# Linear-attention stage: where VectorE works out a head's weight scale relative to its additions to x

### Which function is being tuned?

```python
qkv = silu(hidden @ qkv_w.T)             # per head: q, k, v
def step(kv, blk):
    cq, ck, cv = blk
    scores  = einsum('bhnd,bhmd->bhnm', cq, ck) * diag_decay
    intra   = einsum('bhnm,bhmd->bhnd', scores, cv)
    inter   = einsum('bhnd,bhde->bhne', cq * q_decay, kv)
    kv_next = kv * block_decay + einsum('bhnd,bhne->bhde', ck * k_decay, cv)
    return kv_next, intra + inter
...
xf = xf * rsqrt(mean(xf * xf, -1) + EPS)
return sigmoid(hidden @ gate_w.T) * (norm_w * xf) @ out_w.T
```

### Which lines change?

biggest(h + 1) and scale(h + 1) are called behind the loop with the four additions to x of their slots. The wait for TensorE's sum and the copy of it out of PSUM are split off from scale() as bound(), which stays where scale() was.

```diff
-            def scale(n):
-
+            def bound(n):
                 dve.wait_ge(sem("w_bound"), n + 1)
                 chain(dve.tensor_copy(w_sum[:, :], KVP[:, 3 * P:3 * P + 2]))
+
+            def scale(n):
+
                 apart(dve, sem("apart_dve"))
@@
             for t in FIRST_TILES[:2]:
                 normalise(t)
+            bound(0)
             scale(0)
@@
                     if has0 and g == 2:
-                        scale(h + 1)
+                        bound(h + 1)
                     dve.sem_inc(sem("kv_ready"), 1)
                     dve.wait_ge(sem("score_ps"), m + 1)
                     dve.tensor_tensor(sc[:, :].rearrange("p (c n) -> p c n", c=CH),
                                       TS[:, :].rearrange("p (c n) -> p c n", c=CH),
                                       dt_tab[:, 0, :].unsqueeze(1).to_broadcast([P, CH, P]), ALU.mult)\
                        .then_inc(sem("masked"), 1)
-                    if has0 and g == 1:
-                        biggest(h + 1)
@@
                         dve.tensor_tensor(x[:, tt, :], OUTP[c % 2][:, :], x[:, tt, :], ALU.add)\
                            .then_inc(sem("acc_done"), 1)
+                if has0 and g == 1:
+                    biggest(h + 1)
+                if has0 and g == 2:
+                    scale(h + 1)
```

### What does the profiler show before the change?

The page is one execution under the profiler, slowest core; times in us unless marked ns, Lnnn a source line. Parts: engine busy times, 40 slices in busy tenths (PEclk is TensorE's granted clock), DMA queues, the critical chain, the costliest instruction groups (busy, mean ns, idle before and its releaser), DMA issues.

```text
span 3764.8 us, 69427 instructions
## 1 busy us (share of the span) xinstructions
PE 3431.6 (91%) x22236; PEld 2186.6 (58%) x22236; DVE 2128.2 (57%) x3414; ACT 1524.8 (41%) x2674; POOL 1152.8 (31%) x1269
## 2 busy tenths in 40 slices
PE   6799999999999999999999999958679999999976
PEld 5577677677677677767767777646552222222224
DVE  4544454454444544454454454445777777777746
ACT  2322222232223223223222222223417877777864
POOL 2243333233233233233333323312452222222204
PEclk9899999999999999999999999979888999999998
DMA  1200000000000000000000000020000000000001
GB/s 68 75 16 17 26 18 17 26 18 16 27 18 15 28 18 15 28 18 15 28 18 15 22 24 15 16 76 1 1 5 13 13 14 12 11 13 12 13 4 45
DMA packets 33678, 80.16 MB, mean 21 GB/s; under 512 B 6032, under 2 KB 11856, under 8 KB 29104
## 3 DMA queue, kind: packets, MB, share of 16 engines
q1 hardware_dynamic: 33008, 77.00, 6.4%
q10 hardware_dynamic: 576, 2.10, 0.1%
HBM read 60.99 MB, written 8.39 MB: 18 GB/s over the span
## 4 chain that ended last, share of the span: by engine, by line
PE 73%; DVE 8%; issue 8%; ACT 6%; POOL 2%; DVEq 1%; DMA 1%; ACTq 1%; SPq 0%; POOLq 0%
PE psum L632 18%; PE psum L647 15%; PE psum L707 8%; PE psum L402 6%; PE psum L1542 5%; PE psum L1503 5%; ACT pp L1582 4%; PE psum L727 3%; PE psum L688 3%; PE psum L729 3%; PE psum L1474 2%; DVE kvs L889 2%; PE psum L693 2%; PE psum L677 1%; DVE x L911 1%
## 5 line engine op out<-in xcount | busy, mean ns | idle before, releaser
L1624 DVE TENSOR_REDUCE m<-psum 128x1 f32<-128x1024 f32 x512 | 602.5, 1220 | 197.7 <-PE psum L1476 197.6
L795 ACT ACTIVATE kvt<-psum,w_down 128x512 f32<-128x512 f32 x256 | 175.9, 687 | 1088.3 <-PE psum L647 1088.3
L1582 ACT ACTIVATE pp<-psum 128x512 f32<-128x512 f32 x1024 | 557.4, 598 | 145.4 <-PE psum L1542 129.7
L918 DVE SCALAR_TENSOR_TENSOR y<-gate,at 128x512 f32<-128x512 f32 x128 | 169.7, 1326 | 618.7 <-ACT at L813 618.7
L911 DVE TENSOR_TENSOR x<-psum,x 128x512 f32<-128x512 f32 x512 | 344.5, 688 | 170.0 <-PE psum L707 168.3
L1542 PE MATMUL psum<-qst,kst 98*128 98x512 bf16 x1024 | 354.4, 389 | 36.9 <-ACT pp L1582 19.9
L953 POOL TENSOR_TENSOR w_lo<-w_raw,w_hi 128x512 f16<-128x512 f32 x131 | 168.1, 1294 | 701.6 <-ACT w_hi L763 701.6
L647 PE MATMUL psum<-w_hi,xa_hi 128*128 128x256 f16 x2048 | 352.0, 274 | 0.0
L1542 PEld LDWEIGHTS psum<-qst,kst 98*128 98x128 bf16 x1024 | 88.3, 96 | 412.1 <-ACT pp L1582 399.7
L707 PE MATMUL psum<-ow_hi,y_hi 128*128 128x512 f32 x512 | 247.5, 483 | 78.9 <-DVE x L911 74.8
L647 PE MATMUL psum<-w_lo,xa_hi 128*128 128x256 f16 x2048 | 309.8, 274 | 0.0
(11 more groups left out here) (251 smaller groups left out, 6113.5 us busy)
## 6 DMA issues: line engine op xcount, KB each, us to landing
w_raw<-in_w_heads SPq DMA_DIRECT2D x33, 1024.0 KB, 4.7
ow_raw<-in_ow_heads SPq DMA_DIRECT2D x32, 256.0 KB, 2.6
qup<-qst SPq DMA_DIRECT2D x64, 128.0 KB, 2.2
x<-in_x SPq DMA_DIRECT2D x4, 1024.0 KB, 14.1
dt_tab<-in_decay SPq DMA_DIRECT2D x32, 128.0 KB, 2.0
x_kept<-x SPq DMA_DIRECT2D x1, 4096.0 KB, 16.3
x_in<-x_kept SPq DMA_DIRECT2D x4, 1024.0 KB, 9.1
out_x<-x SPq DMA_DIRECT2D x2, 2048.0 KB, 7.3
```

Of the source, the lines that this page charges most:

```text
L795: act.activation(kvt[:, r, 2 * half:2 * half + 2, :, :], PKV[half].rearrange("p (c a n) -> p c a n", c=2, a=2), ACT.Silu, scale=w_down[:, ...
L918: dve.scalar_tensor_tensor(y1[:, :], gate[:, :], 1.0, at[:, :], ALU.add, ALU.mult)\
L1582: act.activation(pp[:, 4 * (st % 2) + i, :], ST[i % 2][:, :], ACT.Exp, scale=0.25)\
L1624: dve.tensor_reduce(m1[:, i // TB, i % TB:i % TB + 1], SB[i % 2].rearrange("p h n -> p (h n)"), AX, ALU.max).then_inc(sem("max_read"), 1)
```

### What were the times without the change?

| | before |
|---|---|
| median of 3 runs | 3766.49 us |
| the profiled execution's own time | 3766.7 us |
| its span in the profile | 3764.8 us |
| mean granted TensorE clock | 0.972 of full speed |
| TensorE busy | 3431.6 us (91%) |
| VectorE busy | 2128.2 us (57%) |
| ScalarE busy | 1524.8 us (41%) |
| GpSimd busy | 1152.8 us (31%) |
| TensorE's share of the chain that ended last | 73% |
| VectorE's share of it | 8% |

### Did it help?

New time over old: 0.9757, so faster.

| | before | after |
|---|---|---|
| median | 3766.59 us (4 runs) | 3675.72 us (4 runs) |
| ratio, 95% interval | | 0.9757 (0.974 to 0.9774) |
| the profiled execution's own time | 3766.7 us | 3674.71 us |
| span of the profiled execution | 3764.8 us | 3672.9 us |
| mean granted TensorE clock | 0.972 | 0.972 |

The kernel is 90.9 us faster (3766.59 - 3675.72). L795 runs in the changed stage alone, two times in each slot, so the distance between its first and last start measures the stage: 154.5 to 2425.3 us before, 154.2 to 2333.6 us after. That is 91.4 us less; all of the gain lies in the stage.

The account below looks back on a forecast made before the run. TensorE was taken to set the pace of the 32 heads, idling before L707's output matmuls. 31 x 1.94 + 32 x 0.92 = 89.6 us at most, less a few, gave 84 us: 3682 us, range 3673 to 3697 us.

Parts of the forecast that it names:

- The direction: Whole kernel: faster by over 0.2%, given a chance of 0.95.
- the mechanism: Before the output matmuls of L707, TensorE idles for VectorE's additions to x, behind the reduction or scale(): 74.8 us over the run.
- That the reduction would fit in idle time: Slot with g = 1: the 2.28 us reduction, put behind the last addition, fits where VectorE waits for the gate.
- That the idle figures understate the loss: TensorE, L647 to the output matmul: 1.94 us lost over a stated 1.69, and 0.92 us over 0.67.
- The sum of 89.6 us: Most the change can bring over the heads: 31 x 1.94 + 32 x 0.92 us.
- the scale's loss of 0.92 us: One slot after g = 1: scale() before the additions costs TensorE 0.92 us in each of 32 heads.
- the deduction: GpSimd's scaling, about 5 us later, overlaps VectorE's work and may delay the g = 3 additions: a few us off.
- The way to the other side: Later scaling delays GpSimd's low halves for the next head's first projection: 112 us, near 3790 us; little weight, slower 0.03.

### Why was the prediction right?

The forecast was 3682 us, in a range of 3673 to 3697 us; the measured time is 3675.72 us. It lies 2.7 us above the fast end of the range. The direction and the mechanism held; one term was mis-sized and a smaller one was left out, both on the cautious side.

**The main cause** is the place of the reduction of w_raw in VectorE's order. It stood between the score mask (VectorE's multiplication of the attention scores by the decay table) and the four additions to x that free TensorE's two output buffers, and TensorE idled 1.69 us for it in 31 of 32 heads. With the reduction alone moved behind the additions the kernel took 3703.01 us against 3766.77 us: 63.8 us of the 91 us. The scale's five small operations, moved alone, gave the other part, 28.8 us (3737.98 us). That run also had GpSimd's later scaling, which as the cause of the whole gain would have brought it to about 3680 us. TensorE's idle time on these additions fell from 74.8 us to 1.7 us with both.

**That the reduction would fit in idle time** behind the last addition held too. VectorE waited 4.72 us for ScalarE in front of the gate operation of that slot (its multiplication of the attention result by the gate), and still waits 2.53 us with the reduction ahead of it. With the reduction done twice there the kernel took 3675.75 us, as with one.

**That the idle figures understate the loss** was the prediction's reason to count 1.94 us from start to start where the trace states 1.69 us of idle time, and 0.92 us where it states 0.67 us. It holds. The idle time that disappeared is 73.1 us (74.8 - 1.7), and the time fell by 91 us. A head, from one slot with g = 0 to the next by VectorE's gate operation, went from 71.36 us (1519.70 to 1591.06) to 68.48 us (1465.42 to 1533.90); those 2.88 us are what the two start-to-start losses say (1.94 + 0.92 = 2.86). With the recorded idle time alone (1.69 + 0.67 = 2.36) the head would have gone to 69.0 us. The sum of 89.6 us, called the most that the change can bring, was passed by 1.3 us.

**The term that was left out** is a loss in the first head. There VectorE still normalises tiles of x that TensorE turns around (L378), and the reduction stood in front of that work as well, in a slot without any addition to x. The timelines of TensorE in that slot, before and, in the second fence, after:

```profile
172.56 0.38 PE L647 MATMUL psum<-w_hi,xa_hi 128*128 128x256 f16 x2
175.27 0.65 PE L378 MATMUL psum<-ident,l_xn 128*128 128x128 f32 x4 [2.32 <-DVE l_xn L359]
```

```profile
172.28 0.38 PE L647 MATMUL psum<-w_hi,xa_hi 128*128 128x256 f16 x2
172.80 0.66 PE L378 MATMUL psum<-ident,l_xn 128*128 128x128 f32 x4
```

From start to start it is 2.71 us before and 0.52 us after, so 2.19 us were lost. With the reduction alone moved it is 0.51 us, with the scale alone moved 2.70 us. On the other hand the scale's loss of 0.92 us was counted for 32 heads and is there in 31: in the first head VectorE's additions wait for GpSimd, which clears x, with the scale in front (1.55 us) and without (2.60 us). This is TensorE's wait of 1.7 us that is left. The sum is then 31 x 1.94 + 31 x 0.92 + 2.2 = 90.8 us, against 90.9 us measured and 91.4 us in the stage.

**The term that was mis-sized** is the deduction: "I take off a few us for it, and expect 84 us", 5.6 us off the 89.6 us for GpSimd's later scaling. That scaling costs nothing that shows. The scaling did come later. It did push GpSimd's squaring of the attention result (L991) and the addition of the squares (L993) over VectorE's next operations (L879, L883). The timelines of the kernel after show it around the start of the slot with g = 3, GpSimd first and VectorE in the second fence:

```profile
1495.47 6.42 POOL L966 TENSOR_SCALAR w_raw<-w_raw,w_up 128x512 f32<-128x512 f32 x4 [8.27 <-DVE w_up L843]
1501.86 1.22 POOL L991 TENSOR_TENSOR at<-at 128x512 f32<-128x512 f32 x1
1503.16 1.33 POOL L993 TENSOR_TENSOR sq<-sq,at 128x512 f32<-128x512 f32 x1
```

```profile
1502.10 1.26 DVE L879 TENSOR_SCALAR ktok<-kvt,kdec 128x512 f32<-128x512 f32 x1
1503.28 1.75 DVE L883 TENSOR_TENSOR qd<-qT,dt_tab 128x512 f32<-128x512 f32 x1
1505.48 0.29 DVE L890 COPY kvs<-psum 128x128 f32<-128x128 f32 x1 [0.45 <-PE psum L688]
```

In a slot in which GpSimd is silent beside them the same two operations take 0.48 and 0.69 us. They are 1.84 us longer here (1.26 + 1.75 - 0.48 - 0.69). Of this 0.84 us come back in front of them: the gate operation just ahead, which used to meet GpSimd's squares, now takes 0.69 us instead of 1.53 us. The other 1.00 us goes out of VectorE's wait behind them for TensorE's state update (L688), which was 1.46 us before and is 0.45 us now; the states are updated when TensorE's result is there, as before. The additions of that slot start 6.72 us after TensorE's transposes of the slot, before (1558.50 to 1565.22) and after (1501.33 to 1508.05) alike. The wait of 1.46 us was in the trace of the kernel before and was not read.

The Trainium skill, in "SBUF — State Buffer", section "SBUF: two separate sides", says that VectorE and GpSimd share a pair of ports under an exclusive lock. A VectorE operation that needs the pair, because it runs in a two-port mode or has two inputs in SBUF, and a GpSimd operation exclude each other, and whichever comes second blocks until the first one's instruction ends. This trace fits it: the first of the two operations, 0.48 us long when alone, ends 0.28 us after GpSimd's square (1503.36 against 1503.08), and the second, 0.69 us long, ends 0.54 us after GpSimd's addition (1505.03 against 1504.49).

**The way to the other side**, GpSimd's low halves of the weights arriving too late for the next head's first projection (3790 us), did not come about. In the same head ScalarE's first high half, which they wait for, begins at 1502.36 us and GpSimd's first low half at 1504.82 us, 1.24 us long, while the next head's projection of q, which opens the slot with g = 0, begins at 1515.81 us, 9.75 us after that half is done (1504.82 + 1.24 = 1506.06); over the run TensorE waits 8.8 us for a low half before its first projection matmuls, before and after alike.

**Left open**: with the reduction alone moved, the stage became 62.6 us shorter (2270.8 to 2208.2 us between the first and last L795), which 31 x 1.94 + 2.2 = 62.3 us account for. The kernel's time fell by 63.8 us; the rest is of the size of the scatter of the runs (3701.25 to 3703.42 us and 3765.8 to 3768.66 us).

### What carries over to other kernels?

In an engine's in-order queue, work that nobody needs soon belongs behind the operation that frees a buffer for the busiest engine, and in front of the queue's own longest wait. The price of work in front is its length less the slack there: the reduction's 2.28 us cost 1.94 us and half of it, 1.21 us, cost 0.86 us. To read the price, subtract starts on the engine that waits (2.07 - 0.13 us here) rather than the recorded idle time (1.69 us). Before deducting for contention that a later operation will meet, look whether the engine has a wait behind the operations concerned: here 1.00 us of the 1.84 us by which two operations grew disappeared in it, and the rest had been saved just ahead. And look at the first rounds of a loop by themselves: here the same work also stood in front of something that only the first head does, at 2.2 us.

### What did the runs show of the hardware?

A wait costs TensorE about 0.25 us beyond its recorded idle time: 1.94 against 1.69 us, 0.92 against 0.67 us, both in the kernel before, and 0.86 against 0.62 us with half the reduction in front; the excess is the same for three lengths within 0.01 us. What it consists of the records don't show; the first matmul behind a wait is recorded with 0.50 or 0.51 us, and with 0.48 us where there is none.

VectorE's maximum over 2048 values a partition takes 2.28 us and over 1024 values 1.21 us. So splitting it costs 0.14 us (2 x 1.21 - 2.28), and each value 1.04 ns ((2.28 - 1.21) / 1024).
